# Loads in another order, nine expert splits on GpSimd, and masked keys counted while a mask is copied

## The chip, the cores and the metric

The kernel runs on the 8 cores of one Trainium2 chip, each core with two of the sixteen batches and with no exchange between cores. The metric is the device time in microseconds of the slowest core, as the median of several runs. The engines are PE (TensorE), DVE (VectorE), ACT (ScalarE), POOL (GpSimd) and SP (SyncE, which issues DMAs only). DMAs are issued from two queues here: SP's (q1 in the profile) and ACT's (q10). Both are served by the same 16 DMA engines of a core.

## The reference

Cross attention with a gate, then a gated mixture of experts, for 56 tokens a batch against 1500 context tokens:

```python
x = x + tanh(g_xattn) * attention(layernorm(x), ctx, ctx, mask, qw, qb, kw, kb, vw, vb, ow, ob)
    # 16 heads of 8; scores where mask == 0 become -1e9; softmax over the 1500 keys
x = x + tanh(g_ffn) * ffn(layernorm(x), ...)
    # sigmoid gate, top 2 of 8 experts, 128 -> 512 -> gelu -> 128, plus one shared expert;
    # divided by the largest absolute value of the row
```

The mask is a 16 x 56 x 1500 array of integers. A row that is masked everywhere gives equal weights to all its keys.

## The kernel before, in words

A core holds two batches (b = 0, 1) of 56 rows. Each batch's 16 heads are taken as 8 pairs. The keys are projected in fp32 by TensorE (`make_k`, three chunks of 512 columns), and split into an fp16 high and low part: for batch 0 the high part by ACT (`store_k0_hi`) and the low part by DVE (`store_k0_lo`); for batch 1 ACT stores the high part and a full copy (`store_k1`), and POOL takes the difference. The parts are then placed by DMAs in the tile `keys` [partition, batch, pair, key]: rows 0 to 63 hold the four terms of each key (`place_keys`: twelve DMAs for batch 0, three chunks by four terms; four DMAs for batch 1), rows 64 to 127 the mask, as a 0/1 row for each query (`MROW` is 64). The mask rows are the same for each of the 8 pairs, so they are made once, for pair 0, by DVE out of `mask_raw` (`mask_raw == 0`), and copied to the other seven.

**Mask copies before.** In batch 0 pairs 1 and 2 are copied by DVE, pair 3 by ACT, pairs 4 to 7 by one DMA from ACT's queue (`copy_mask`, 750 KB). In batch 1 pairs 1 to 3 go by one DMA (562.5 KB) and pairs 4 to 7 by another (750 KB), both from ACT's queue. ACT also sums the absolute values of each mask row (`sum_mask`), out of which DVE makes `any_row` (is any key allowed?), PE spreads it over the partitions (`spread_any`), DVE makes `any_key`, and the queries are multiplied by it (`weigh_queries`) to give `qrs`, the stationary side of every score product.

**The two attention passes.** The first pass computes each row's largest score. `score_chunk(g)` multiplies one pair by one chunk of keys into one of two PSUM buffers (`ring`), and DVE reads the maximum of it (`read_max(g)`); g runs over 2 batches x 8 pairs x 3 chunks = 48. In the first twelve, g = 0 to 3 read key chunk 0, 4 to 7 chunk 1 and 8 to 11 chunk 2. Between these twelve, PE computes batch 1's keys and both passes' values. `merge_max` and `turn_max` turn the maxima of 12 chunks into a row, which ACT copies (`copy_max`). The second pass has 24 units u: `score_tiles(u)` (8 products, keys on partitions), exponentials on ACT (`probs`), and `weigh_values(u)` two units later; the remaining score chunks are put between them, two or three to a unit, so that g = 24 (the first of batch 1) stands in unit 4 or 5. `divide` and `sum_heads` on DVE and `project` on PE end the attention.

**The weights.** Nine experts (the shared one first) of 512 KB are loaded to four staging buffers by SP. For the first seven ACT multiplies one by 64 in place (`scale_weights`) after the units listed in `SCALE_AFTER`, and POOL splits it in two fp16 parts. A load from the fifth on waits for the split that frees its buffer. The last two (`BY_POOL = 7`) are scaled and split by DVE after its last score chunk, interleaved with `divide(1)`, `sum_heads(2)` and `divide(2)`. After the attention the second layer norm and the nine experts follow.

The order of each engine is written out by hand; semaphores tie the engines. The lines that matter (of the profile): 250 to 253 (SP's first loads), 258 (placement of batch 0), 269 (`late`, constants), 273 (placement of batch 1), 266 (weights), 314 and 315 (batch 1's context and mask, from ACT's queue), 337 (`sum_mask`), 343 (`scale_weights`), 352 (`copy_mask`), 392 (exponentials), 446 (`spread_any`), 509 (`score_chunk`), 542 (`score_tiles`), 562 (`weigh_values`), 577 (`project`), 774 (`read_max`), 811 (mask rows of batch 1), 830 and 833 (DVE's weight splits), 965 and 967 (POOL's).

Of the kernel before, what the change touches and what calls it, by code (L numbers as in the profile page):

```python
# [52 lines left out]
BY_POOL = 7  # L53
# [3 lines left out]
SCALE_AFTER = (4, 7, 9, 12, 14, 17, 19)  # L57
# [25 lines left out]
def constants():  # L83
# [7 lines left out]
    row_mask[MROW:ROWS] = skip  # L91
# [17 lines left out]
def flamingo_kernel(nc, d, out):  # L109
    with ExitStack() as ctx:  # L110
# [177 lines left out]
        def _(act):  # L288
            nc.scalar.dma_start(early[:, 0:FIRST_COLS], d["early"][:, 0:FIRST_COLS]).then_inc(s["first_loaded"], 16)
            nc.scalar.dma_start(early[:, FIRST_COLS:EARLY_COLS],  # L290
# [121 lines left out]
        def _(pe):  # L412
# [76 lines left out]
            def score_chunk(g):  # L489
# [543 lines left out]
```

## Time and profile before

| | us |
|---|---|
| median of 3 runs | 103.57 (103.24 to 103.83) |
| the profiled execution | 103.02 |
| its span (first to last instruction), slowest core | 101.0 |
| around the span | 2.0 |
| spans of the eight cores | 96.3 to 101.0 |
| busy PE, DVE, ACT, POOL | 82.2, 68.6, 57.7, 36.4 |
| DMA traffic of a core | 13.18 MB, of it 7.79 MB read from HBM |

The span leaves out what lies before the first and after the last instruction, 2.0 us. All rows are of core 3 unless another is named; core 3 is one of the two longest. PE is busy for 81% of the span, but the share says little, as the stages have different limits.

### The profile page before, as it was taken

The numbers are of one execution on the slowest core, as the hardware profiler recorded it, in microseconds if no ns is written. First come the engines' busy times: TensorE is split into PE (matmuls) and PEld (weight loads), VectorE is DVE, ScalarE is ACT, GpSimd is POOL, SyncE is SP. The second block draws the span as 40 slices with busy tenths as digits, with TensorE's granted clock in tenths as the row PEclk, the third lists the DMA queues.
The fourth block names the chain that finished last, engine by engine and source line by source line (L and its number), as shares of the span: only waits on it lengthen the run. The fifth ranks groups of instructions, "written<-read, shape, count | busy, mean of one in ns | idle before, by whom it ended". The sixth has DMA issues, their size and how long they took to land.

```text
span 101.0 us, 2630 instructions; the slowest of 8 cores (96.3 to 101.0 us)
## 1 busy us (share of the span) xinstructions
PE 82.2 (81%) x1080; PEld 61.6 (61%) x1080; DVE 68.6 (68%) x153; ACT 57.7 (57%) x102; POOL 36.4 (36%) x35
## 2 busy tenths in 40 slices
PE   5848999069997399969993998999977968999960
PEld 5735788046696254636652675676755947788740
DVE  4611864025699298869993789958975767797962
ACT  0512599404472965477519997799950039999000
POOL 7100004000480028019106989957992000445000
PEclk9999999855799999999999999999999999999999
DMA  2894279999939999999970066345000000000000
GB/s 53 124 281 148 67 168 290 213 261 249 212 80 248 200 204 255 207 255 262 253 271 26 11 208 208 107 135 180 6 0 0 6 0 0 0 6 0 0 0 23
DMA packets 5972, 13.18 MB, mean 130 GB/s; under 512 B 641, under 2 KB 2913, under 8 KB 5962
## 3 DMA queue, kind: packets, MB, share of 16 engines
q1 hardware_dynamic: 4410, 9.20, 37.0%
q10 hardware_dynamic: 1552, 3.83, 15.0%
q8 instruction: 8, 0.13, 0.5%
q14 instruction: 2, 0.02, 0.1%
HBM read 7.79 MB, written 0.06 MB: 78 GB/s over the span
## 4 chain that ended last, share of the span: by engine, by line
PE 36%; DMA 30%; DVE 14%; ACT 7%; POOL 6%; issue 5%; SPq 0%; ACTq 0%
DMA keys<-keys 12%; DMA keys<-k_pair 9%; PE ring L509 6%; PE st L425 5%; DMA ctx_in<-in_ctx 5%; DVE max_part L774 4%; POOL w_pair L967 4%; PE pv L562 4%; PE ring L673 4%; PE st L542 4%; DMA w_raw<-in_w 3%; PE st L656 2%; DVE w_pair L830 2%; ACT hid L407 2%; POOL w_pair L965 2%
## 5 line engine op out<-in xcount | busy, mean ns | idle before, releaser
L774 DVE TENSOR_REDUCE max_part<-ring 112x1 f32<-112x512 f32 (+1 forms) x48 | 31.0, 675 | 12.6 <-PE ring L509 12.5
L392 ACT ACTIVATE probs<-st 128x896 f32<-128x896 f32 x24 | 21.5, 918 | 5.8 <-PE st L542 5.6
L509 PE MATMUL ring<-keys,qrs 121*112 121x512 f16 (+1 forms) x48 | 19.5, 416 | 4.8 <-DMA keys<-k_pair 3.6
L967 POOL TENSOR_TENSOR w_pair<-w_raw,w_pair 128x1024 f16<-128x1024 f32 x7 | 15.8, 2254 | 0.6
L542 PE MATMUL st<-qrs,keys 121*128 121x112 f16 x192 | 13.5, 213 | 1.6 <-ACT probs L392 1.5
L542 PEld LDWEIGHTS st<-qrs,keys 121*128 121x128 f16 x192 | 11.3, 100 | 5.1 <-ACT probs L392 2.3
L562 PE MATMUL pv<-probs,v_ext 128*32 128x112 f32 (+1 forms) x384 | 14.0, 265 | 0.3 <-DVE sums L793 0.3
L965 POOL CAST w_pair<-w_raw 128x1024 f16<-128x1024 f32 x7 | 7.7, 1107 | 12.5 <-ACT w_raw L343 12.5
L509 PEld LDWEIGHTS ring<-keys,qrs 121*112 121x112 f16 x48 | 6.3, 135 | 9.5 <-issue 6.6
L562 PEld LDWEIGHTS pv<-probs,v_ext 128*32 128x32 f32 (+1 forms) x384 | 8.5, 109 | 4.3 <-issue 3.2
L940 POOL TENSOR_TENSOR qrs<-queries,any_key 121x448 f16<-121x448 f16 x3 | 3.1, 1034 | 19.9 <-ACT queries L347 12.9
L343 ACT ACTIVATE w_raw<-w_raw 128x1024 f32<-128x1024 f32 x7 | 7.4, 1054 | 2.7 <-DMA w_raw<-in_w 2.7
L407 ACT ACTIVATE hid<-st,late 128x112 f32<-128x112 f32 x36 | 8.9, 482 | 0.0
L425 PE MATMUL st<-ctx_in,early 128*128 128x256 f32 (+1 forms) x16 | 7.2, 576 | 1.8 <-DMA ctx_in<-in_ctx 1.8
L971 POOL TENSOR_TENSOR hid_pair<-hid,hid_pair 128x448 f16<-128x448 f32 x3 | 3.4, 1147 | 13.1 <-DVE hid_pair L903 13.1
L416 PE MATMUL ring<-ones_h 128*128 128x128 f16 x88 | 7.2, 253 | 1.1 <-DVE ones_h L686 1.1
L416 PEld LDWEIGHTS ring<-ones_h 128*128 128x128 f16 x88 | 6.6, 117 | 1.2 <-DVE ones_h L686 1.1
L949 POOL TENSOR_TENSOR k_pair<-k_raw,k_pair 128x512 f16<-128x512 f32 (+1 forms) x3 | 3.4, 1133 | 10.0 <-ACT k_raw L329 9.9
L656 PE MATMUL st<-xn_pair,w_pair 128*128 128x112 f16 x108 | 6.4, 213 | 0.7 <-ACT hid L407 0.7
L434 PE MATMUL st<-w_v,ctx_in 128*128 128x128 f32 x48 | 6.6, 277 | 0.0
L434 PEld LDWEIGHTS st<-w_v,ctx_in 128*128 128x128 f32 x48 | 6.4, 191 | 0.1
L425 PEld LDWEIGHTS st<-ctx_in,early 128*128 128x128 f32 x16 | 4.5, 297 | 2.9 <-issue 2.2
(131 smaller groups left out, 110.7 us busy)
## 6 DMA issues: line engine op xcount, KB each, us to landing
w_raw<-in_w SPq DMA_DIRECT2D x9, 512.0 KB, 8.2
keys<-keys ACTq DMA_DIRECT2D x2, 750.0 KB, 14.5
keys<-k_pair SPq DMA_DIRECT2D x4, 375.0 KB, 5.9
keys<-k_pair SPq DMA_DIRECT2D x8, 128.0 KB, 9.3
ctx_in<-in_ctx ACTq DMA_DIRECT2D x1, 750.0 KB, 8.0
keys<-keys ACTq DMA_DIRECT2D x1, 562.5 KB, 12.2
ctx_in<-in_ctx SPq DMA_DIRECT2D x2, 256.0 KB, 5.7
keys<-k_pair SPq DMA_DIRECT2D x4, 119.0 KB, 8.4
```

The source lines that it names most:

```text
L392: nc.scalar.activation(probs[:, u % NPROB, :, :], st[:, u % 2, :, 0:UW], ACT.Exp).then_inc(s["exps_done"], 1)
L407: nc.scalar.activation(hid[:, e % NHID, c, :], up_bank(e)[:, c * T:(c + 1) * T], ACT.Gelu, bias=up_bias[:, e * HC + c:e * HC + c + 1], sca ...
L416: nc.tensor.matmul(bank[:, 0:P], ones_h[:, :], ones_h[:, :], start=True, stop=True)
L425: mm = nc.tensor.matmul(bank[:, at:end], w_k, ctx_in[:, b, c * CH + at:c * CH + end], start=True, stop=True)
L434: mm = nc.tensor.matmul(v_bank[b][c][:, j % 4 * D:(j % 4 + 1) * D], ctx_in[:, b, j * P:(j + 1) * P], w_v, start=True, stop=True)
L509: nc.tensor.matmul(ring[0:QW, g % 2, 0:width(c)], qrs[0:ROWS, b, p, :, :].rearrange("r h q -> r (h q)"), keys[0:ROWS, b, p, chunk(c)], sta ...
L542: mm = nc.tensor.matmul(st[:, u % 2, i, QW * p:QW * (p + 1)], keys[0:ROWS, b, HP * f + p, at:at + P], qrs[0:ROWS, b, HP * f + p, :, :].rea ...
L562: mm = nc.tensor.matmul(pv[CW * g:CW * (g + 1), QW * f:QW * (f + 1)], v_ext[0:m, b, j, VW * h:VW * h + CW], probs[0:m, u % NPROB, i, QW * ...
L656: mm = nc.tensor.matmul(up_bank(e)[:, c * T:(c + 1) * T], w_pair[:, e, 0, w, c * P:(c + 1) * P], xn_pair[:, x, :], start=(w == x == 0), st ...
L774: nc.vector.tensor_reduce(max_part[:, b * PAIRS + p, c:c + 1], ring[0:QW, g % 2, 0:width(c)], AX.X, ALU.max).then_inc(s["max_read"], 1)
L965: nc.gpsimd.tensor_copy(w_pair[:, e, :, 0, :], w).then_inc(s["w_hi_done"], 1)
L967: nc.gpsimd.tensor_tensor(w_pair[:, e, :, 1, :], w, w_pair[:, e, :, 0, :], ALU.subtract).then_inc(s["w_split"], 1)
```

## The change

Six things, all in the first 80 us:

1. SP's queue starts with batch 0's context instead of the tokens; the tokens are loaded from ACT's queue. Batch 1's context (750 KB) goes from ACT's queue, where it was issued in the middle of the first stage, to SP's queue, right behind the first mask. Batch 1's mask (375 KB) goes to SP's queue behind the twelve placements of batch 0. The first expert's weights are loaded ahead of batch 1's placements instead of behind them.
2. The mask is no longer summed from `mask_raw`. ACT's copy of one pair of the mask rows counts the masked keys with the same instruction (`count_masked`): pair 3 in batch 0, pair 1 in batch 1, whose pair 1 therefore leaves the DMA (375 KB stay, pairs 2 and 3). `row_mask` now holds NK = 1500 where it held 1, and `any_row` is `row_mask > masked`.
3. In batch 0 this copy and the DMA of pairs 4 to 7 stand ahead of ACT's second and third key part. In batch 1 all three `store_v` stand between the count and the issue of the DMA of pairs 4 to 7.
4. PE's work beside the first twelve score chunks moves back by two: the last chunk of batch 0's values goes beside g = 0 and 1 (it was ahead of g = 0), batch 1's keys beside 2 to 7, its values beside 8 to 13. `spread_any(1)` goes from ahead of g = 12 to behind g = 15, into another PSUM bank.
5. DVE makes batch 1's mask rows behind `read_max(7)` (it was 10), and its `any_row` one chunk later than before, behind 12.
6. POOL splits all nine experts, ACT scales all nine (after units 2, 6, 8, 10, 12, 14, 16, 18, 21), and DVE's two splits are gone.

```diff
-BY_POOL = 7
-SCALE_AFTER = (4, 7, 9, 12, 14, 17, 19)
+SCALE_AFTER = (2, 6, 8, 10, 12, 14, 16, 18, 21)
...
-    row_mask[MROW:ROWS] = skip
+    row_mask[MROW:ROWS] = NK * skip
...
+        any_bank = (pv[:, 0:S], misc[:, UW:UW + S])
...
         def _(sp):
-            sp.dma_start(x_tok[:, :], d["x"]).then_inc(s["x_loaded"], 16)
             sp.dma_start(ctx_in[:, 0, 0:CH], d["ctx"][0, :, 0:CH]).then_inc(ctx0_loaded[0], 16)
             sp.dma_start(ctx_in[:, 0, chunk(1)], d["ctx"][0, :, chunk(1)]).then_inc(ctx0_loaded[1], 16)
             sp.dma_start(mask_raw[MROW:P, 0, :], d["mask"][0, :, :]).then_inc(mask_loaded[0], 16)
+            sp.dma_start(ctx_in[:, 1, 0:NK], d["ctx"][1, :, :]).then_inc(ctx1_loaded, 16)
...
+            sp.dma_start(mask_raw[MROW:P, 1, :], d["mask"][1, :, :]).then_inc(mask_loaded[1], 16)
             sp.dma_start(late[:, :], d["late"]).then_inc(s["late_loaded"], 16)
+            load_weights(0)
             for part in range(2):
                 sp.wait_ge(s["k1_lo_made" if part else "k1_hi_made"], NCH)
                 for r in (part, part + 2):
                     sp.dma_start(keys[r:MROW:NTERM, 1, :, 0:NK], k_pair[:, 1, part, :]).then_inc(k1_placed, 16)
 
-            load_weights(0)
...
         def _(act):
             nc.scalar.dma_start(early[:, 0:FIRST_COLS], d["early"][:, 0:FIRST_COLS]).then_inc(s["first_loaded"], 16)
+            nc.scalar.dma_start(x_tok[:, :], d["x"]).then_inc(s["x_loaded"], 16)
...
-            nc.scalar.dma_start(ctx_in[:, 1, 0:NK], d["ctx"][1, :, :]).then_inc(ctx1_loaded, 16)
-            nc.scalar.dma_start(mask_raw[MROW:P, 1, :], d["mask"][1, :, :]).then_inc(mask_loaded[1], 16)
...
-            def sum_mask(b):
-
-                act.wait_ge(mask_loaded[b], 16)
-                if b:
-                    act.wait_ge(s["abs_done"], b)
-                nc.scalar.activation(mask_size[MROW:ROWS, :], mask_raw[MROW:ROWS, b, :], ACT.Abs,
-                                     accum_out=mask_abs[MROW:ROWS, b:b + 1]).then_inc(s["abs_done"], 1)
+            def count_masked(b, p):
+
+                act.wait_ge(s["mask1_made" if b else "mask0_made"], 1)
+                nc.scalar.activation(keys[MROW:ROWS, b, p, 0:NK], keys[MROW:ROWS, b, 0, 0:NK], ACT.Copy,
+                                     accum_out=masked[MROW:ROWS, b:b + 1]).then_inc(s["mask_counted"], 1)
...
+            copy_mask(1, 2, HP, mask1_copied[0])
+            count_masked(1, 1)
+            for c in range(NCH):
+                store_v(1, c)
+            copy_mask(1, HP, PAIRS, mask1_copied[1])
...
                 if g == CHUNKS:
                     pe.wait_ge(k1_placed, 64)
-                    pe.wait_ge(mask_copied[1], 16)
+                    pe.wait_ge(mask1_copied[0], 16)
+                    pe.wait_ge(s["mask_counted"], B)
...
             for g in range(HALF_CHUNKS + 2):
                 score_chunk(g)
...
+                beside(g)
                 if g == HALF_CHUNKS - 1:
                     pe.wait_ge(s["any_done"], 1)
-                    keep_clock(8, pv)
+                    keep_clock(4, pv)
                     turn_max(0)
-                    spread_any(1)
             pe.wait_ge(s["v_stored"], NCH * B)
-            keep_clock(6, st[:, 1, 1, :])
+            keep_clock(4, st[:, 1, 1, :])
...
+                if u == 0:
+                    spread_any(1)
...
-                if g == 10:
+                if g == 7:
                     dve.wait_ge(mask_loaded[1], 16)
                     nc.vector.tensor_scalar(keys[MROW:P, 1, 0, 0:NK], mask_raw[MROW:P, 1, :], 0.0, None,
                                             ALU.is_equal).then_inc(s["mask1_made"], 1)
-                if g == HALF_CHUNKS - 1:
+                if g == HALF_CHUNKS:
                     make_any_row(1)
...
-            for e in range(BY_POOL):
+            for e in range(NE):
                 w = w_raw[:, e % STAGED, :, :]
                 pool.wait_ge(s["w_scaled"], e + 1)
                 nc.gpsimd.tensor_copy(w_pair[:, e, :, 0, :], w).then_inc(s["w_hi_done"], 1)
```

Three places of the order show what stands where. The first is the start of ACT's program, from the first key part on; before:

```order
L306 ACTIVATE k_pair<-st,early 128x512
L312 ACTIVATE q_pair<-q_raw 128x112
L313 ACTIVATE ident_half<-early 128x128
L314 DMA ctx_in<-in_ctx 128x1500
L315 DMA mask_raw<-in_mask 64x1500
L306 ACTIVATE k_pair<-st,early 128x512
L337 ACTIVATE mask_size,mask_abs<-mask_raw 57x1500
L347 ACTIVATE queries<-ring 64x448
L306 ACTIVATE k_pair<-misc,early 128x476
L347 ACTIVATE queries<-ring 64x448
L362 ACTIVATE keys<-keys 57x1500
L352 DMA keys<-keys 64x4x1500
```

and now:

```order
L308 ACTIVATE k_pair<-st,early 128x512
L314 ACTIVATE q_pair<-q_raw 128x112
L315 ACTIVATE ident_half<-early 128x128
L335 ACTIVATE keys,masked<-keys 57x1500
L350 DMA keys<-keys 64x4x1500
L308 ACTIVATE k_pair<-st,early 128x512
L345 ACTIVATE queries<-ring 64x448 x2
L308 ACTIVATE k_pair<-misc,early 128x476
```

The two loads are gone from here, and the copy with its DMA stands ahead of the second key part. The second place is SP's queue, now:

```order
L250 DMA ctx_in<-in_ctx 128x512
L251 DMA ctx_in<-in_ctx 128x512
L252 DMA mask_raw<-in_mask 64x1500
L253 DMA ctx_in<-in_ctx 128x1500
L258 DMA keys<-k_pair 16x8x512 x8
L258 DMA keys<-k_pair 16x8x476 x4
L269 DMA mask_raw<-in_mask 64x1500
L270 DMA late<-in_late 128x574
L266 DMA w_raw<-in_w 128x1024
L275 DMA keys<-k_pair 16x8x1500 x4
L277 DMA pick_down<-in_pick_down 41x1152
L266 DMA w_raw<-in_w 128x1024 x8
```

Batch 1's context is now ahead of all twelve placements of batch 0, and its mask behind them. The third place is DVE behind its last score chunk; before, with the experts' splits L830 and L833:

```order
L830 TENSOR_SCALAR w_pair<-w_raw 128x2x512
L833 SCALAR_TENSOR_TENSOR w_pair<-w_raw,w_pair 128x2x512
L799 RECIPROCAL misc<-misc 128x56
L802 TENSOR_TENSOR attn<-sums,misc 128x56
L788 TENSOR_SCALAR own_pv<-pv,late 128x56
L793 SCALAR_TENSOR_TENSOR sums<-pv,late,own_pv 128x56
L830 TENSOR_SCALAR w_pair<-w_raw 128x2x512
L833 SCALAR_TENSOR_TENSOR w_pair<-w_raw,w_pair 128x2x512
L799 RECIPROCAL misc<-misc 128x56
L802 TENSOR_TENSOR attn<-sums,misc 128x56
```

Now only the four small kinds are left there (L796, L799, L785 and L790 of the changed program), with nothing between them.

## Rows read from the trace of the kernel before

**Rows 1.** Span and mean granted clock (1.0 is 2.4 GHz) of core 1.

```profile
core 1: 96.4 us, clock 0.993
```

**Rows 2.** Timeline of core 3, first stage: start us, us, engine, line [idle before <-releaser].

```profile
2.12 0.57 SPq L253 DMA_DIRECT2D mask_raw<-in_mask  x1
10.31 0.34 ACTq L314 DMA_DIRECT2D ctx_in<-in_ctx  x1
14.64 0.66 ACTq L352 DMA_DIRECT2D keys<-keys  x1
21.20 0.64 PE L509 MATMUL ring<-keys,qrs 121*112 121x512 f16 x1 [3.61 <-DMA keys<-k_pair]
22.44 0.58 SPq L269 DMA_DIRECT2D late<-in_late  x1
```

**Rows 3.** Core 1, timeline of PE: score chunks g = 0, 4 and 7, first unit.

```profile
17.93 0.39 PE L509 MATMUL ring<-keys,qrs 121*112 121x512 f16 x1 [1.52 <-DMA keys<-k_pair]
...
21.61 0.42 PE L509 MATMUL ring<-keys,qrs 121*112 121x512 f16 x1 [0.90 <-DMA keys<-k_pair]
...
23.56 0.38 PE L509 MATMUL ring<-keys,qrs 121*112 121x512 f16 x1
...
32.84 0.57 PE L542 MATMUL st<-qrs,keys 121*128 121x112 f16 x8
```

**Rows 4.** Stretches of core 3: busy us of five engines, granted clock, DMA share, GB/s.

```profile
5.00:10.00 5.00, 3.18 (x8) 2.33 (x9) 0.80 (x4) 1.10 (x2) 0.00 (x0) 1.00 0.74 220
12.00:14.00 2.00, 2.00 (x16) 1.91 (x16) 0.95 (x3) 1.95 (x4) 0.00 (x0) 1.00 0.41 45
18.00:20.00 2.00, 0.00 (x0) 0.00 (x0) 0.00 (x0) 0.79 (x2) 0.00 (x0) 0.90 1.06 216
22.00:24.00 2.00, 2.00 (x6) 1.33 (x5) 1.27 (x2) 0.00 (x0) 0.00 (x0) 0.50 1.07 263
```

**Rows 5.** DMA issues of core 3: KB each, median us from issue to landing.

```profile
keys<-k_pair SPq DMA_DIRECT2D x4, 375.0 KB, 5.9
ctx_in<-in_ctx ACTq DMA_DIRECT2D x1, 750.0 KB, 8.0
mask_raw<-in_mask SPq DMA_DIRECT2D x1, 375.0 KB, 8.1
late<-in_late SPq DMA_DIRECT2D x1, 287.0 KB, 6.5
```

**Rows 6.** Core 3, timeline around g = 12: batch 1's mask until the first unit.

```profile
31.34 0.94 DVE L811 TENSOR_SCALAR keys<-mask_raw 64x1500 f16<-64x1500 int32 x1
33.02 1.45 ACT L337 ACTIVATE mask_size<-mask_raw 57x1500 f16<-57x1500 int32 x1 [1.96 <-DVE keys L811]
34.90 0.20 PE L446 MATMUL pv<-any_row,ones_h 57*128 57x56 f16 x1 [1.31 <-DVE any_row L718]
36.02 0.57 PE L542 MATMUL st<-qrs,keys 121*128 121x112 f16 x8
```

**Rows 7.** Core 3, weights and end of attention: a row of the page's part 5, then timelines.

```profile
L967 POOL TENSOR_TENSOR w_pair<-w_raw,w_pair 128x1024 f16<-128x1024 f32 x7 | 15.8, 2254 | 0.6
...
52.73 1.06 ACT L343 ACTIVATE w_raw<-w_raw 128x1024 f32<-128x1024 f32 x1 [2.70 <-DMA w_raw<-in_w]
71.12 3.52 ACT L392 ACTIVATE probs<-st 128x896 f32<-128x896 f32 x4
...
72.62 1.94 DVE L833 SCALAR_TENSOR_TENSOR w_pair<-w_raw,w_pair 128x1024 f16<-128x1024 f32 x1
75.28 0.47 PE L577 MATMUL ring<-late,attn 128*112 128x128 f32 x2 [0.69 <-DVE attn L802]
```

**Rows 8.** Core 3, the chain of work that ended last (start us, us): its two longest pieces.

```profile
11.53 9.54 DMA keys<-k_pair
...
32.32 12.17 DMA keys<-keys
```

**Rows 9.** Core 0, timeline of PE: its first unit.

```profile
37.80 0.95 PE L542 MATMUL st<-qrs,keys 121*128 121x112 f16 x8
```

More of the change, by code:

```diff
@@ L353, in copy_mask @@
                                     keys[MROW:P, b, 0:1, 0:NK].to_broadcast([MPAD, p1 - p0, NK])).then_inc(done, 16)
+            count_masked(0, HP - 1)
+            copy_mask(0, HP, PAIRS, mask0_copied)
             store_k0_hi(1)
-            sum_mask(0)
             store_queries(0)
+            store_queries(1)
             store_k0_hi(2)
-            store_queries(1)
-            act.wait_ge(s["mask0_made"], 1)
-            nc.scalar.activation(keys[MROW:ROWS, 0, HP - 1, 0:NK], keys[MROW:ROWS, 0, 0, 0:NK],
-                                 ACT.Copy).then_inc(s["mask0_copied"], 1)
-            copy_mask(0, HP, PAIRS, mask_copied[0])
             for c in range(NCH):
@@ L368, in _ @@
                 store_k1(c)
-            store_v(1, 0)
-            store_v(1, 1)
-            copy_mask(1, 1, HP, mask_copied[1])
-            sum_mask(1)
-            copy_mask(1, HP, PAIRS, mask_copied[2])
-            store_v(1, 2)
+            copy_mask(1, 2, HP, mask1_copied[0])
[3 more added lines that the diff above has]
+            copy_mask(1, HP, PAIRS, mask1_copied[1])
             nc.scalar.activation(tanh_g[:, :], gates[0:T, :], ACT.Tanh).then_inc(s["gates_tanh"], 1)
@@ L444, in spread_any @@
                 else:
-                    pe.wait_ge(s["any_done"], b)
-                nc.tensor.matmul(pv[:, 0:S], ones_h[MROW:ROWS, :], any_row[MROW:ROWS, b, :],
+                    pe.wait_ge(s["k1_stored"], 2)
+                nc.tensor.matmul(any_bank[b], ones_h[MROW:ROWS, :], any_row[MROW:ROWS, b, :],
                                  start=True, stop=True).then_inc(s["any_spread"], 1)
@@ L505, in score_chunk @@
                 if g == HP - 1:
-                    pe.wait_ge(s["mask0_copied"], 1)
+                    pe.wait_ge(s["mask_counted"], 1)
                 if g >= 2:
@@ L825, in _ @@
                     sum_heads(g // HALF_CHUNKS - 2)
-            for i, e in enumerate(range(BY_POOL, NE)):
-                dve.wait_ge(w_loaded[e % STAGED], 16 * (e // STAGED + 1))
-                w = w_raw[:, e % STAGED, :, :]
-                nc.vector.tensor_scalar(w_pair[:, e, :, 0, :], w, W_SCALE, None, ALU.mult)\
-                    .then_inc(s["w_late_hi_done"], 1)
-                dve.wait_ge(s["w_late_hi_done"], i + 1)
-                nc.vector.scalar_tensor_tensor(out=w_pair[:, e, :, 1, :], in0=w, scalar=W_SCALE,
-                                               in1=w_pair[:, e, :, 0, :], op0=ALU.mult,
-                                               op1=ALU.subtract).then_inc(s["w_late_split"], 1)
-                if i == 0:
-                    divide(1)
-                    sum_heads(2)
-                if i == 1:
-                    divide(2)
+            divide(1)
+            sum_heads(2)
+            divide(2)
             sum_heads(2 * B - 1)
```

72 lines of the change are left out of this document (36 added, 36 removed).

## The prediction

> **What bounds the kernel now.** I read the spans of the cores first. Core 3, the slowest together with core 0, takes 101.0 us (the table) and core 1 takes 96.4 [rows 1], for the same program. The reader is to look for the place where they part. The timelines show it in the first stage: the first score chunk starts at 21.20 on core 3 [rows 2] and at 17.93 on core 1 [rows 3], the first unit of the second pass at 36.02 [rows 6] and 32.84 [rows 3], and at 37.80 on core 0 [rows 9]. From the first unit to the end the three need 65.0, 63.6 and 63.2 us. So the slow cores are slow by what happens before the first unit, and core 3 by 1.8 us more in the units.
>
> The first score chunk waits for a DMA, the placement of batch 0's first keys (3.61 us idle before it) [rows 2]. The last of these pieces, issued at 11.53, took 9.54 us [rows 8], while batch 1's context, issued at 10.31 [rows 2], took 8.0 us to land [rows 5], with batch 1's mask behind it. Between 12 and 14 the DMA moved 45 GB/s, against 220 from 5 to 10 and 216 from 18 to 20 [rows 4]: the core waited for data from memory just as all eight cores asked for the same load. TensorE then has nothing to do, and its granted clock is 0.50 (1.2 GHz) from 22 to 24 [rows 4]. That is the first bound: DMA.
>
> The second wait is before g = 12. ACT can sum batch 1's mask only when it is through with waiting for DVE's mask rows (made at 31.34 + 0.94), needs 1.45 us from 33.02, and PE's `spread_any`, which stands ahead of g = 12, starts at 34.90 [rows 6]. From the mask rows to the first unit PE does little: 3.7 us.
>
> The third: on core 3 the chain goes through the mask copy for batch 1, issued at 32.32 and landing 12.17 us later [rows 8], because batch 1's key pieces and the first weights are ahead of it. The second expert's weights come late for the same reason: ACT waits 2.70 us for them [rows 7], which is most of core 3's extra 1.8 us. The fourth is DVE's second weight split, which ends at 74.56; `divide(2)` stands behind it and PE's `project` waits for that until 75.28 [rows 7].
>
> **The change, part by part.** All positions are for a slow core.
>
> *Loads.* The loads up to the first mask land at 2.12 + 8.1 = 10.2 [rows 2, 5]. Batch 1's 750 KB now follow directly: at 220 GB/s [rows 4] 3.5 us, so 13.7. Behind it are the four pieces of chunk 0, 512 KB, at 216 GB/s [rows 4] 2.4 us, and some 1.5 us until the semaphore is seen (estimate: the first mask's 375 KB landed 8.1 us after its issue [rows 5], some 1.5 more than the 1.7 of its data and the 4.8 of the 1050 KB ahead of it): 17.6. The DMA of mask pairs 4 to 7 is now issued at about 12.3 instead of 14.64 [rows 2], since nothing but the mask rows and one ACT copy stand ahead of it, and it may slow the last piece: issues seem to be served about in the order of issue, as batch 1's copy, issued last, took 12.17 us [rows 8] where the key pieces ahead of it took 5.9 [rows 5]. If half of its 750 KB goes ahead, 1.7 us more. Bounds 17.6 and 21.2; I take 18.9, the early side, because the pieces are issued first. The tokens loaded 0.4 us later cost nothing (their layer norm ends 2.8 us before PE needs it); the same 0.4 us earlier for the context is within the rounding. ACT's copy ahead of `store_k0_hi(1)` delays chunk 1's high part by 2 us; it hides behind the DMA queue, which is then occupied with chunk 0 and the mask until past 18. If that cover were gone it would be 2 us on g = 4.
>
> *Batch 1's mask.* It takes the place of `late`, which was issued at 22.44 and landed 6.5 us later, 28.9 [rows 2, 5]. What the DMA must move until then is 287 KB less, 1.3 us, and the idle DMA time from 10 to 14 is partly filled: 27.2, between 26.0 and 28.0. DVE now asks for it behind `read_max(7)`. With g = 0 at 18.9 and core 1's distance from g = 0 to g = 7, 5.6 us [rows 3], that read ends at 25.2. So the change adds a wait of about 2.0 us on DVE, behind which the reads of g = 8 to 11 are queued, and PE with them (two buffers). Then: mask rows 0.94, four reads at the 0.65 a chunk of g = 4 to 7 [rows 3], the merge 0.2 (estimate, a tenth of a read's width): 30.9. PE turns the maxima and goes on with g = 12 at 31.4 (estimate: 0.5 for eight tiny products and the handover) without waiting for `spread_any`. The last values are now beside g = 13: until 32.6; three short ACT instructions (`store_v`, tanh, `copy_max`) and the handovers, as before from 34.90 + 0.20 to 36.02 [rows 6] and one `store_v` more, 1.6 to 2.0: first unit at 34.6 (between 33.8, had core 1's pace held, and 36.0, no gain). Against 36.02 on core 3 this is **-1.4**, against core 0's 37.80 **-3.2**: the new time hangs on the sum of the DMA traffic, not on each core's luck with one load.
>
> *Units.* Batch 1's copy is 187.5 KB shorter, and is issued at 28.2 instead of 32.32. The weights of expert 0 are 512 KB ahead of batch 1's keys, 2.4 us. Counted in bytes behind the mask's 27.2 less the landing (25.9): 287 + 512 + 1500 + 375 = 2674 KB at 205 GB/s, 13.0 us, and 1.3 to land: 40.2; g = 24 stands in unit 4, at about 40.6. Hidden, by a hair. Pick and expert 1: 604 KB, 43.2, needed after unit 6, about 44.6: the stall of 2.70 us [rows 7] goes, and with it the 1.8 us that core 3's units take longer than core 0's. Late next are experts 2 and 3 (with the second copy, 1774 KB, until 51.8, needed at about 50.8): **+0.4**. On core 3 -1.8 + 0.4, on core 0 +0.4.
>
> *Experts on POOL.* Two more splits: 2.25 each for the difference [rows 7] and at most as much for the fp16 copy ahead of it, so at most 9 us behind the scaling after unit 21, near 73: done by 82 at the latest. The ninth expert's turn comes behind eight others and the second layer norm. Free; if POOL were not done, PE would wait at expert 8. ACT gets two more scalings of 1.06 [rows 7]; of the nine, three instead of two stand in the last eight units, where no score chunks are left and ACT sets the pace: **+1.0**. `divide(2)` no longer waits for DVE: PE's `project` and last `weigh_values` come at the end of the exponentials (71.12 + 3.52 = 74.64) instead of 0.6 (`project`, 75.28) to 1.1 us later [rows 7]: **-1.1**. The count in ACT's copy costs one short read of the accumulator, as `sum_mask` did; `spread_any` behind g = 15 leaves `qrs` of batch 1 at about 39, before 40.6: nothing. Eight fewer clock-keeping matmuls: nothing.
>
> **Sum.** Core 0: 101.0 - 3.2 + 0.4 + 1.0 - 1.1 = 98.1; core 3: 101.0 - 1.4 - 1.4 - 0.1 = 98.1. For the slowest of eight cores, which share the memory in the longer first load, I add 0.7: 98.8. With the 2.02 around the span, 100.8, against 103.02 of the profiled execution: -2.2. That execution was 0.55 below the median of the runs shown (103.57); on that scale the forecast is **101.4**.
>
> **Rivals.** *A, the copy takes turns with the keys.* Batch 1's context with its long rows and the keys' short ones were in flight together on core 3, and the keys hardly moved: 9.54 us for a piece issued at 11.53 [rows 8]. If the mask copy of 3000-byte rows, issued early, shares with pieces of 1024-byte rows, three quarters of the traffic are the copy's until it is through; chunk 0 lands at 19.7 and g = 0 stays at 21.2, with the clock at 0.50 behind it [rows 4] and g = 7 read at 29. Then the first unit comes at 36.9: with the 63.2 of core 0, the +0.3 of the sum and +0.5 for colder products, 100.9 of span, time 103.5. Against it speaks the order of issue, above. The Trainium skill ("DMA: Bandwidth & Descriptors", section "Queues, rings and completion order") says that each DMA engine goes round between the queues that have work, a packet at a time; by that rule rival A is what happens, and the trace agrees as far as the context and the keys go.
>
> *B, weights late.* With nine scalings inside the units, ACT, and PE behind it, waits for each load that is late. If the DMA moves 190 GB/s instead of 205 behind batch 1's mask, expert 3 lands near 55 and each later one behind it; from 51 on, each microsecond is one of the kernel: +3.5, so 104.9. Against it: ACT's stall before was a single one, and the traffic is smaller.
>
> *C, all cores become as core 1,* whose first unit was at 32.84 [rows 3]: the first unit at 33.5, with 63.2, 0.3 and 0.3 for the slowest, makes 97.3 of span, 99.9.
>
> *D, the mask's wait is longer* and eats the whole gain without more: within A's range.
>
> **How the numbers follow.** Forecast 0.55 (100.2 to 102.6), A with D 0.20, B 0.13, C 0.12. The range reaches from C to just past A and leaves out B's far part: 99.5 to 103.9. About 0.5%, or 0.5 us, is what a measurement here can tell from no change: faster than 103.05 are the forecast, C and a little of A, 0.70; within 0.5%, most of A, 0.13; slower, B and the rest, 0.17.
>
> **What would show it.** Right: g = 0 at 18 to 19.8 on every core; an idle DVE of 1 to 3 us waiting for batch 1's mask behind eight reads; no wait of PE for `any_row`; no wait for the second expert; `project` released by an exponential; spans within 3 us of each other. Wrong: g = 0 past 20.5 (A), ACT idle for `w_raw` over 1 us in sum (B), a first unit past 36, or a chain through POOL.

## The result, and the profile after

| | before | after |
|---|---|---|
| median of 20 runs each, on the same chip | 103.65 us | 104.20 us (103.04 to 105.47) |
| ratio of undisturbed runs, 95% interval | | 1.0142 [1.0089, 1.0195] |
| profiled execution, span of the slowest core | 103.02, 101.0 | 104.39, 102.3 |
| spans of the eight cores | 96.3 to 101.0 | 98.7 to 102.3 |
| busy PE, DVE, ACT, POOL of that core | 82.2, 68.6, 57.7, 36.4 | 82.7, 62.8, 58.2, 41.5 |

The change makes the kernel 1.4% slower; 2.1% faster was forecast. Ratios here leave out executions in which one die ran at a lower clock than the other; the medians hold all runs, so the two can differ by about one per cent. By the medians of the table the loss is 0.5%. That it is slower is clear of the noise, how much is not.

The page of the kernel after, core 7: the granted clock and GB/s in 40 slices, and the shares of the chain that ended last.

```profile
PEclk9999557999995579999999999999999999999999
...
GB/s 44 266 207 311 117 172 177 183 196 133 132 242 269 197 204 245 324 274 238 235 38 2 197 115 125 187 208 0 0 6 0 6 0 0 0 6 0 0 0 22
...
PE 55%; DMA 15%; DVE 12%; ACT 7%; issue 4%; SPq 3%; ACTq 1%; DVEq 0%
```

The clock sinks in two places, from 10 to 15 us and from 31 to 36 us. Both stand behind a wait for a DMA, and the chain names the two (start us, us):

```profile
1.66 8.31 DMA early<-in_early
...
23.40 6.96 DMA mask_raw<-in_mask
```

The first wait, timeline of core 7 of the kernel after. `early` holds the constants and query weights.

```profile
10.00 0.42 ACT L301 ACTIVATE place_q<-early 128x256 f16<-128x256 f32 x1 [5.39 <-DMA early<-in_early]
...
10.02 0.45 PE L455 MATMUL st<-early,xn 112*128 112x112 f32 x1 [3.55 <-DMA early<-in_early]
...
12.92 0.94 DVE L743 TENSOR_SCALAR keys<-mask_raw 64x1500 f16<-64x1500 int32 x1
```

The same two instructions and the load on core 7 of the kernel before:

```profile
7.25 0.42 ACT L299 ACTIVATE place_q<-early 128x256 f16<-128x256 f32 x1 [3.12 <-DMA early<-in_early]
...
9.00 0.39 PE L462 MATMUL st<-early,xn 112*128 112x112 f32 x1
...
early<-in_early ACTq DMA_DIRECT2D x1, 184.0 KB, 6.0
```

PE stands idle for 3.55 us before the product that turns the tokens, where before it stood behind key products and never waited. Three stretches of core 7 (columns as in [rows 4]) show what follows on the clock: nothing on PE from 8 to 10, then 0.50 until 16, with PE busy again for 1.6 to 2.0 of each 2 us. Before, core 3 had 1.00 there [rows 4].

```profile
8.00:10.00 2.00, 0.00 (x0) 0.00 (x0) 0.00 (x0) 0.00 (x1) 0.00 (x0) 0.98 0.98 325
10.00:12.00 2.00, 1.61 (x5) 1.26 (x6) 0.56 (x3) 0.99 (x2) 0.00 (x0) 0.50 0.35 131
...
14.00:16.00 2.00, 2.00 (x14) 1.81 (x14) 0.00 (x0) 1.97 (x3) 0.00 (x0) 0.50 0.83 200
```

The second wait, around g = 12, is the answer to [rows 6]: g = 8 with the value products beside it and g = 9, then batch 1's mask rows on DVE, g = 10 held up behind them, its value products and g = 11, then g = 12, the last value part and the first unit.

```profile
26.27 0.41 PE L504 MATMUL ring<-keys,qrs 121*112 121x476 f16 x1 [0.22 <-DMA keys<-k_pair]
26.52 0.61 PE L427 MATMUL st<-w_v,ctx_in 128*128 128x128 f32 x4
26.96 0.37 PE L504 MATMUL ring<-keys,qrs 121*112 121x476 f16 x1
...
30.38 0.94 DVE L808 TENSOR_SCALAR keys<-mask_raw 64x1500 f16<-64x1500 int32 x1 [3.98 <-DMA mask_raw<-in_mask]
...
32.06 0.64 PE L504 MATMUL ring<-keys,qrs 121*112 121x476 f16 x1 [4.28 <-DVE max_part L771]
32.50 1.06 PE L427 MATMUL st<-w_v,ctx_in 128*128 128x128 f32 x4
33.35 0.61 PE L504 MATMUL ring<-keys,qrs 121*112 121x476 f16 x1
...
35.63 0.68 PE L504 MATMUL ring<-keys,qrs 121*112 121x512 f16 x1
...
37.95 0.60 ACT L320 ACTIVATE v_ext<-st 128x512 f32<-128x512 f32 x1 [2.50 <-PE st L427]
...
39.42 0.57 PE L537 MATMUL st<-qrs,keys 121*128 121x112 f16 x8 [0.42 <-ACT qrs L374]
```

DVE waits 3.98 us for the mask, and PE 4.28 us for DVE. Behind that wait the clock is down again, in the columns of [rows 4]:

```profile
32.00:34.00 2.00, 1.94 (x8) 1.82 (x9) 1.23 (x4) 1.98 (x3) 0.00 (x0) 0.50 1.03 197
```

So from g = 10 to 11 takes 1.29 us, where from g = 8 to 9, with the same four value products between them, it took 0.69. On seven of the eight cores the granted clock fell to 0.50 between 28 and 36 us. On core 5 it stayed at 1.00, and there g = 10 to 11 takes 0.69.

The units themselves are near the forecast (`project` no longer waits for `attn`, no wait for weights on this core):

```profile
L341 ACT ACTIVATE w_raw<-w_raw 128x1024 f32<-128x1024 f32 x9 | 9.5, 1052 | 0.0
...
76.46 0.47 PE L572 MATMUL ring<-late,attn 128*112 128x128 f32 x2
```

The cores differ, so what follows is compared by means over the eight cores of one profiled execution of each kernel, read from each core's timeline: the start of a score chunk g or of the first unit, in us. Two kernels have a second trace in the table (a1 is the changed kernel, c3_again is c3), and their rows differ by at most 0.2 us at g = 0 and 0.9 at the first unit. A smaller difference than that between two rows shows nothing by itself.

| kernel | g = 0 | g = 4 | g = 8 | g = 12 | first unit | mean span |
|---|---|---|---|---|---|---|
| before | 19.3 | 23.4 | 27.5 | 33.7 | 34.9 | 98.6 |
| after | 18.9 | 22.9 | 26.3 | 33.8 | 37.3 | 100.3 |
| a1_after_again | 19.1 | 23.0 | 26.6 | 33.0 | 36.4 | 100.0 |
| b2_tokens_late | 20.7 | 24.8 | 29.1 | 35.5 | 36.8 | 100.7 |
| e4_tokens_first | 17.6 | 22.6 | 26.0 | 32.7 | 35.8 | 98.7 |
| e1_ctx_after_early | 18.8 | 23.5 | 27.1 | 33.8 | 36.9 | 100.2 |
| e5_mask_g10 | 19.0 | 23.1 | 26.7 | 31.9 | 35.5 | 99.7 |
| e8_mask_behind_ctx | 19.4 | 23.4 | 26.4 | 31.2 | 34.3 | 97.7 |
| e2_mask_from_act | 19.0 | 24.0 | 27.9 | 32.4 | 35.4 | 99.1 |
| c1_tokens_and_mask | 18.7 | 24.7 | 28.4 | 33.3 | 36.3 | 100.4 |
| e10_copy_late | 18.4 | 24.7 | 28.9 | 34.5 | 37.7 | 101.0 |
| b1_spread_later | 19.9 | 23.8 | 27.8 | 32.3 | 33.5 | 99.0 |
| c3_tokens_and_g10 | 17.4 | 22.3 | 25.3 | 30.1 | 33.7 | 97.7 |
| c3_again | 17.5 | 22.4 | 25.6 | 30.6 | 34.1 | 98.1 |
| c4_scale_later | 17.7 | 22.6 | 25.7 | 30.5 | 34.0 | 97.3 |

After against before: the first stage is 0.5 to 1.2 us ahead until g = 8, loses it by g = 12, and the first unit is 2.5 us late (1.6 in a1). From there to the end it takes 62.9 instead of 63.7 us.

### The profile page after: what moved, and what is told of

It reads as the page before. It is cut to its first block, busy times and chain, and to the rows that moved or that the text cites. A ratio compares the mean times of both kernels' runs of the same rounds, so it can differ in the third digit from the quotient of the medians.

```text
span 102.3 us, 2618 instructions; the slowest of 8 cores (98.7 to 102.3 us)
## 1 busy us (share of the span) xinstructions
PE 82.7 (81%) x1074; PEld 62.4 (61%) x1074; DVE 62.8 (61%) x149; ACT 58.2 (57%) x103; POOL 41.5 (41%) x39
## 3 DMA queue, kind: packets, MB, share of 16 engines
q1 hardware_dynamic: 4506, 10.30, 37.4%
## 4 chain that ended last, share of the span: by engine, by line
PE 55%; DMA 15%; DVE 12%; ACT 7%; issue 4%; SPq 3%; ACTq 1%; DVEq 0%
PE pv L557 11%; PE ring L504 10%; DMA early<-in_early 8%; PE st L537 8%; DMA mask_raw<-in_mask 7%; PE st L427 4%; PE ring L670 4%; SPq L258 3%; DVE max_part L771 3%; PE st L653 2%; ACT hid L400 2%; PE ring L466 2%; PE st L418 2%; PE misc L418 2%; PE pv L670 2%
## 5 line engine op out<-in xcount | busy, mean ns | idle before, releaser
L952 POOL TENSOR_TENSOR w_pair<-w_raw,w_pair 128x1024 f16<-128x1024 f32 x9 | 19.2, 2135 | 0.7
L950 POOL CAST w_pair<-w_raw 128x1024 f16<-128x1024 f32 x9 | 9.3, 1034 | 5.2 <-ACT w_raw L341 5.2
L341 ACT ACTIVATE w_raw<-w_raw 128x1024 f32<-128x1024 f32 x9 | 9.5, 1052 | 0.0
L427 PEld LDWEIGHTS st<-w_v,ctx_in 128*128 128x128 f32 x48 | 8.5, 230 | 0.4
L427 PE MATMUL st<-w_v,ctx_in 128*128 128x128 f32 x48 | 8.4, 313 | 0.0
L320 ACT ACTIVATE v_ext<-st 128x512 f32<-128x512 f32 x6 | 3.6, 602 | 4.8 <-PE st L427 4.8
L335 ACT ACTIVATE keys<-keys 57x1500 f16<-57x1500 f16 x2 | 2.9, 1452 | 6.0 <-DVE keys L808 4.7
L418 PE MATMUL st<-ctx_in,early 128*128 128x256 f32 (+1 forms) x16 | 6.3, 511 | 0.0
(131 smaller groups left out, 103.9 us busy)
```

The source lines that it names most:

```text
L341: nc.scalar.activation(w, w, ACT.Copy, scale=W_SCALE).then_inc(s["w_scaled"], 1)
L418: mm = nc.tensor.matmul(bank[:, at:end], w_k, ctx_in[:, b, c * CH + at:c * CH + end], start=True, stop=True)
L427: mm = nc.tensor.matmul(v_bank[b][c][:, j % 4 * D:(j % 4 + 1) * D], ctx_in[:, b, j * P:(j + 1) * P], w_v, start=True, stop=True)
L950: nc.gpsimd.tensor_copy(w_pair[:, e, :, 0, :], w).then_inc(s["w_hi_done"], 1)
L952: nc.gpsimd.tensor_tensor(w_pair[:, e, :, 1, :], w, w_pair[:, e, :, 0, :], ALU.subtract).then_inc(s["w_split"], 1)
```

## The experiments

Two theories were set against each other. *Tokens*: the tokens in ACT's queue, ahead of `early`, make the whole first chain late. *Mask*: batch 1's mask, last of SP's queue in the first stage and asked for three reads earlier, takes DVE's wait ahead of g = 12. Rivals were batch 1's long rows of context beside `early`, the early mask copy, and nine experts on POOL. All edits are to the changed kernel unless "kernel before" is said; the kernel before was 103.5 to 103.9 us in every series. Each ratio is to the kernel before of the same series; differences between ratios of two series are rougher, as e1 will show.

### The late `early`: what makes it late

**e4_tokens_first.**

```diff
 def _(sp):
+    sp.dma_start(x_tok[:, :], d["x"]).then_inc(s["x_loaded"], 16)
...
 def _(act):
-    nc.scalar.dma_start(x_tok[:, :], d["x"]).then_inc(s["x_loaded"], 16)
```

> The changed kernel with the 56 KB of tokens back at the head of SP's queue. If the late `early` (7 to 8 us to land instead of 5.6) comes from its place behind the tokens in ACT's queue, it lands 1 to 2 us earlier and the first key part with it, ratio 1.00 to 1.01; if it comes from the 750 KB of batch 1's context beside it, nothing moves: 1.010 to 1.018.

102.96 us (102.28 to 104.99, 12 runs), ratio 0.9989 [0.9944, 1.0034]: 1.5% under the changed kernel's ratio (1.3% by the medians), from one line. g = 0 comes 1.3 us earlier, the first unit 1.5. `early` lands 5.2 us after its issue in the mean of the cores, instead of 7.3. What follows moves with it: batch 1's mask rows start at 27.9 instead of 29.0, so the two theories are not independent.

**e1_ctx_after_early.**

```diff
+    sp.wait_ge(s["early_loaded"], 16)
     sp.dma_start(ctx_in[:, 1, 0:NK], d["ctx"][1, :, :])
```

> The changed kernel, but SP waits for the second part of `early` (identity, query weights) before it issues batch 1's context. Theory T1 (the 750 KB of long rows starve ACT's queue: `early` landed at 10.0 instead of 6.8 in the profiled cores, and every first step hangs on it): the first key part is stored at 8.5 to 9.3 as before, the load of `early` takes under 6 us, the kernel gains 1 to 2 us on the changed one, so a ratio to the kernel before of 0.995 to 1.005. Rival T2 (only the wait for batch 1's mask counts, since DVE stands at g = 7 whatever comes first): the start is earlier but the mask lands when it did and the ratio stays at 1.014.

103.64 us (12 runs), ratio 1.0004 [0.9956, 1.0052]. ACT still waits 4.0 us for `early` in the mean of the cores (4.4 in after, 2.4 in before), g = 0 doesn't move and the mean span is 100.2: batch 1's context is not what makes `early` late. The ratio is lower than after's by 1.4%, and 0.8% by the medians, which the profiled execution doesn't show; I leave that open. It also says how far ratios of two series can be compared: an edit that moves little in the trace shows about as much as e4. What carries the first theory is therefore the trace of e4 and the next run, which is compared with the kernel before directly.

**b2_tokens_late**, the same line in the kernel before, alone.

> The kernel before with one line moved: the tokens are loaded from ACT's queue, between the two parts of `early`. If the place of the tokens costs by itself, `early` lands about a microsecond later than before (the first high key part ends about 10.0 instead of 8.9) and the median is 0.5 to 1.5 us above the kernel before. If it costs only beside batch 1's context of 6000-byte rows in the other queue, the first high key part moves by less than 0.5 us and the median is within 0.5 us of the kernel before.

104.98 us (6 runs), ratio 1.0112 [1.0059, 1.0164]: the first theory. Moving 56 KB costs 1.1% by itself. Every start in the table is 1.3 to 1.9 us later than in before. The DMA issues of three kernels (KB, median us to landing) show the trade: core 3 of this one, then core 7 of after, then core 3 of c3_tokens_and_g10, where the tokens are back on SP's queue.

```profile
ctx_in<-in_ctx SPq DMA_DIRECT2D x2, 256.0 KB, 4.3
...
early<-in_early ACTq DMA_DIRECT2D x1, 184.0 KB, 6.2
...
x_tok<-in_x ACTq DMA_DIRECT2D x1, 56.0 KB, 5.7
```

```profile
ctx_in<-in_ctx SPq DMA_DIRECT2D x2, 256.0 KB, 3.3
...
early<-in_early ACTq DMA_DIRECT2D x1, 184.0 KB, 8.3
...
x_tok<-in_x ACTq DMA_DIRECT2D x1, 56.0 KB, 3.9
```

```profile
ctx_in<-in_ctx SPq DMA_DIRECT2D x2, 256.0 KB, 6.2
...
early<-in_early ACTq DMA_DIRECT2D x1, 184.0 KB, 5.4
```

In these rows the context comes 2 to 3 us earlier, and `early` 1 to 3 us later, where ACT, PE and DVE all wait for it. In the mean of the eight cores `early` takes 5.3 us in before, 6.9 in b2 and 7.3 in after, and its first use on ACT starts at 6.5, 8.6 and 9.1. The tokens too land late enough (5.7 us after issue on core 3 of b2) that on three of its eight cores PE waits for the layer norm instead. The Trainium skill ("DMA: Bandwidth & Descriptors", section "Queues, rings and completion order") lets each DMA engine go round between its queues, a packet at a time; by that rule 56 KB put ahead of `early` in one queue hold it up by themselves and by the other queue's turns. The trace agrees in kind: SP's 256 KB pieces land earlier and `early` later, by more than the 0.3 us that 56 KB take at 220 GB/s. In size, an estimate: 56 KB are 112 rows of 512 bytes, and as many rows of 2 KB from SP's queue make 280 KB in all, 1.3 us at 220 GB/s [rows 4]; with the 0.45 us of later issue that is 1.7, against 2.1 (b2) and 2.6 (after) measured on ACT. The rest is not accounted for. No run puts the tokens behind `early` in ACT's queue, so the turns between the queues are argued, and only the cost of the tokens' place is shown.

### The mask's wait

**e5_mask_g10**: DVE asks for the mask where it did before.

```diff
-                if g == 7:
+                if g == 10:
                     dve.wait_ge(mask_loaded[1], 16)
```

> The changed kernel, but DVE asks for batch 1's mask behind its eleventh read as before (g = 10), not behind the eighth. If the 3 to 4 us between g = 8 and g = 11 are a wait of three reads for a mask that lands late, those reads go ahead of it and 1 to 2 us come back, ratio 0.995 to 1.008. If the wait only moves (the twelfth read and the merge hang on it then), the ratio stays within 1.008 to 1.018.

103.70 us (12 runs), ratio 1.0008 [0.9936, 1.0079]: 1.3% under after by the ratios, 0.5% by the medians, which is no more than e1 shows. g = 12 comes 1.9 us earlier (1.1 against a1). From the first unit to the end it takes 64.2 us instead of 62.9, so part is given back, and the mean span is only 0.6 less. Asking for the data before it was there is a loss, with the load in the same place; how large it is alone, this run doesn't settle. c3 below measures the same edit on top of e4: 0.9826 and 0.9872 against 0.9989.

**e8_mask_behind_ctx**: the mask's load right behind batch 1's context on SP's queue, ahead of the twelve placements.

> The changed kernel, but batch 1's mask is loaded on SP's queue right behind batch 1's context, ahead of the twelve placements. The wait of DVE for it goes (3 to 4 us); chunk 0 of the keys lands 1.7 us later (375 KB at 220 GB/s), g = 0 at 20.5 to 21.5 instead of 19.1 on the mean. Net 1 to 2 us earlier than the changed kernel at the first unit, ratio 0.99 to 1.005.

102.84 us (100.44 to 105.55, 12 runs), ratio 0.9988 [0.9923, 1.0053]. In its trace the first unit is 3.1 us earlier and the spans are within 1.6 us of each other, but that is the fastest of its 12 executions, 100.44 us, 1.7 below the next; its row in the table is not a typical one. **e2_mask_from_act** (the load issued from ACT's queue, behind `ident_half`) gave 103.07 us (6 runs, no ratio):

> The changed kernel, but batch 1's mask is issued from ACT's queue where it was before (after `ident_half`), instead of from SP behind the twelve placements. T2: DVE's wait of 4 us behind the eighth read goes, chunk 0 of the keys lands 1.5 us later, the first unit comes 2 to 3 us earlier than in the changed kernel, ratio 0.985 to 0.995. T1: the first steps are as late as in the changed kernel and the gain is under 1 us, ratio 1.005 to 1.014.

### Two repairs together

**c1_tokens_and_mask** (e4 with e8) and **e6_both** (e1 with e2).

> The changed kernel with the tokens back at the head of SP's queue and batch 1's mask right behind batch 1's context. Each of the two alone brought 1.5%. If they are independent (one is the start of the chain, the other a wait behind g = 7), they add: first unit at 33 to 34 on the mean, ratio 0.975 to 0.99. If both only shorten the same stretch, ratio 0.99 to 1.00.

104.18 us (6 runs, no ratio): the gains don't add. g = 4 comes at 24.7, 2.0 later than in e4. With the tokens first, the 375 KB of mask stand ahead of chunk 1's key pieces at a time when these are already wanted. Why e8, with a later start, has g = 4 at 23.4 all the same stays open; one is a fast execution of its kernel and the other, 104.84 us, is not, so a part of it can be chance.

> Both edits: batch 1's context waits for `early`, and batch 1's mask is issued from ACT's queue. If the two costs add, the first unit is at 33 to 35 on every core and the ratio 0.965 to 0.98; if they cover each other, the ratio is that of the better of the two alone.

104.68 us (12 runs), ratio 1.0085 [1.0037, 1.0134], g = 4 at 25.5: the same again.

**c3_tokens_and_g10** (e4 with e5): neither repair brings a load into the first stage.

> The changed kernel with the tokens back at the head of SP's queue and DVE asking for batch 1's mask behind g = 10 again. If the two repairs add where no load is moved into the first stage, 104.2 - 1.2 - 0.5 to 1.0: 102.0 to 102.5, the fastest so far, with the first unit near 35. If they don't add (all repairs end in the same DMA traffic), 103.0 to 103.7, with the time back in waits for batch 1's key pieces or for an expert's weights in units 4 to 12.

101.99 us (100.96 to 103.56, 7 runs), ratio 0.9826 [0.9788, 0.9864]; once more, beside c4, 102.04 (13 runs), 0.9872 [0.9789, 0.9954]. The two effects add within the noise: 1.5% and 1.3% under the changed kernel's 1.0142 would be 0.986. The median of c3, 102.0, lies inside the band of the forecast (100.2 to 102.6). Core 3, its slowest: the stretches that answer to 8 to 12 us above, the mask rows without a wait, the first unit.

```profile
8.00:10.00 2.00, 1.63 (x6) 1.05 (x5) 0.28 (x1) 0.69 (x1) 0.00 (x0) 1.00 1.11 229
10.00:12.00 2.00, 2.00 (x8) 1.17 (x7) 1.31 (x4) 0.50 (x2) 0.00 (x0) 1.00 0.91 237
...
29.51 0.98 DVE L808 TENSOR_SCALAR keys<-mask_raw 64x1500 f16<-64x1500 int32 x1
...
35.17 0.57 PE L537 MATMUL st<-qrs,keys 121*128 121x112 f16 x8 [0.40 <-ACT qrs L374]
...
48.94 1.06 ACT L341 ACTIVATE w_raw<-w_raw 128x1024 f32<-128x1024 f32 x1 [1.76 <-DMA w_raw<-in_w]
```

Its last row is the next bound: ACT waits 1.2 to 2.5 us for weights on every core.

**c4_scale_later**: c3 with `SCALE_AFTER = (2, 7, 9, 11, 13, 15, 17, 19, 21)`.

> As c3_tokens_and_g10, with the nine experts scaled after units 2, 7, 9, 11, 13, 15, 17, 19 and 21. If ACT's wait of 1.2 to 2.5 us for the second expert's weights is on the path, most of one unit (1.65 us) is taken out of it: 101.0 to 101.6, and the time from u6 to u12 falls from 10.3 to about 9.5. If the later experts' scalings then stand beside the last units, where ACT sets the pace, it is given back there: 101.8 to 102.5, with a longer stretch from u18 to the layer norm.

101.21 us (99.9 to 102.52, 6 runs), ratio 0.9813 [0.9641, 0.9985]; the wait sinks to 0 to 1.5 us, unit 6 to 12 takes 9.3 instead of 10.3, 12 to 18 9.1 instead of 9.8, and unit 18 to the second layer norm 14.8 instead of 14.0. Faster than the kernel before; against c3 the intervals overlap. It is the fastest median.

> c3_tokens_and_g10 once more, as the base of c4_scale_later and to see whether it beats the kernel before a second time: 101.5 to 102.5, ratio 0.978 to 0.988. If its first result was the luck of one chip, 103 or more.

> The changed kernel itself, once more and beside the two others. If the 1.4% of its first comparison stands, 104.0 to 104.9 with a ratio of 1.005 to 1.02. If that was the luck of one chip, a ratio within 0.5% of 1, and the repairs that gave 1.4% against it gave less.

The changed kernel once more: 104.15 us (6 runs, no ratio), mean span 100.0. Its median was again above before's 103.76, by 0.4%; that doesn't settle the size of the loss better than the first comparison.

### The other parts

**e10_copy_late**: `copy_mask(0, HP, PAIRS, mask0_copied)` moved behind `store_k0_hi(2)`.

> The changed kernel with this one edit alone: the DMA of mask pairs 4 to 7 of batch 0 issued behind the third key part. With taking turns: g = 0 and g = 4 earlier by 1 to 2 us on the mean. Since DVE then waits for batch 1's mask anyway, the time stays (ratio 1.008 to 1.018) if that wait covers the gain, and falls to 1.00 if the mask lands earlier too.

105.19 us (6 runs), ratio 1.0220 [1.013, 1.031]. g = 0 gains 0.5 us and g = 4 loses 1.8. Core 7 of it, then of after: g = 4 waits for chunk 1's pieces, which share the DMA with the copy.

```profile
25.08 0.67 PE L504 MATMUL ring<-keys,qrs 121*112 121x512 f16 x1 [3.58 <-DMA keys<-k_pair]
```

```profile
23.30 0.42 PE L504 MATMUL ring<-keys,qrs 121*112 121x512 f16 x1 [1.46 <-DMA keys<-k_pair]
```

So the early copy looks right: it uses the DMA while chunk 1 isn't split yet. By time alone it isn't shown, as the interval overlaps after's. **c2_copy_late_too** (the same edit on c1):

> As the kernel before it, and the DMA of mask pairs 4 to 7 of batch 0 is issued behind ACT's third key part and the queries (as in the kernel before the change), not right behind the mask rows. If the copy takes turns with the placements of keys (rival A of the prediction), chunks 0 and 1 land 1 to 3 us earlier (g = 0 before 18.5, g = 4 before 22 on the mean) and g = 12, which needs the copy, is not later: ratio 0.965 to 0.985. If the order of issue protects the keys, nothing moves.

104.23 us (12 runs), ratio 1.0054 [0.9997, 1.0111]: nothing gained over c1.

**e7_loads_undone**: the tokens on SP, batch 1's context and mask on ACT's queue as before, the rest changed.

> The changed kernel with three loads put back: the tokens first on SP's queue, batch 1's context and mask issued from ACT's queue behind `ident_half`. Kept: the counting copy, expert 0's weights ahead of batch 1's keys, the work beside the chunks, all experts on POOL. Theory L (the order of the loads is what costs; the rest of the change gains what was forecast for it): the spread of the cores' first chunk comes back (17.7 to 21.4), no wait for the mask, first unit 1 to 2 us ahead of the kernel before on the same kind of core, ratio 0.975 to 0.99. Rival W (ACT's copy ahead of the second key part and the values moved beside g = 12 and 13 cost too): ratio 0.995 to 1.01.

104.80 us (7 runs), ratio 1.0191 [1.0100, 1.0281]. g = 0 is at 21.0 in the mean, and on core 7:

```profile
24.13 0.65 PE L504 MATMUL ring<-keys,qrs 121*112 121x512 f16 x1 [6.85 <-DMA keys<-k_pair]
```

The kernel before has g = 0 at 19.3. The early copy is the likely cause, as it now stands in one queue with the context and the mask, ahead of the last key pieces; no run moves the copy alone here, so that is argued. The copy's new place seems to need the context's new place.

**e3_experts_alone**: the kernel before with nine experts on POOL and the new `SCALE_AFTER`.

> The kernel before with the part on the experts alone: all nine scaled by ACT after units 2, 6, 8 ... 21 and split by POOL, none by DVE. By the prediction +1.0 for ACT's third scaling in the last units and -1.1 for `divide(2)` cancel, and the second expert's scaling now stands at unit 6, earlier than its weights land: ratio 0.995 to 1.01. Rival: the loads are served so late here that ACT waits longer at units 6 and 8 than before, ratio 1.01 to 1.03.

105.95 us (6 runs), ratio 1.0253 [1.0186, 1.0320]. The slowest core:

```profile
L343 ACT ACTIVATE w_raw<-w_raw 128x1024 f32<-128x1024 f32 x9 | 9.5, 1053 | 5.3 <-DMA w_raw<-in_w 5.3
...
53.45 1.06 ACT L343 ACTIVATE w_raw<-w_raw 128x1024 f32<-128x1024 f32 x1 [3.90 <-DMA w_raw<-in_w]
```

ACT waits 2.1 to 5.3 us for weights on every core, where before it waited at most 2.7. This part needs the part that loads the first weights ahead of batch 1's keys.

**b1_spread_later**: the kernel before with batch 1's mask rows behind g = 7 and `spread_any(1)` behind g = 15.

> The kernel before with the order of the mask work alone: DVE makes batch 1's mask rows behind g = 7, `any_row` one chunk later, and `spread_any(1)` stands behind g = 15 in another bank. All loads as before, so the mask is there when asked for. The stretch from g = 11 to g = 12 falls from 4.1 us to 2, the rest stays: ratio 0.975 to 0.985. Rival: g = 12 then waits for something else (the DMA of mask pairs 4 to 7, qrs), ratio 0.99 to 1.00.

104.39 us (12 runs), ratio 0.9977 [0.9903, 1.0051]; the median is 0.9% above the kernel before's 103.51, so no gain either way. From g = 11 to 12 it takes 1.6 instead of 4.1 us and the first unit is 1.3 earlier, but the first six units take 12.0 instead of 10.8: PE waits for batch 1's keys, and ACT up to 3.4 us for weights. The late loads take the gain back.

## Why the prediction was wrong

Forecast 101.4, faster; it is 104.2, outside the range of 99.5 to 103.9.

1. **"The tokens loaded 0.4 us later cost nothing": failed.** The term was taken from the issue time of the tokens alone (0.45 us), and its cover from the layer norm. What stood behind the tokens in ACT's queue was not priced: `early` lands 7.3 us after its issue in the mean, instead of 5.3 (8.3 and 6.0 on core 7). Cost, by e4, 1.3 to 1.5%, and 1.1% alone (b2). "The same 0.4 us earlier for the context is within the rounding" is the other half of the same miss.
2. **g = 0 at 18.9 (17.6 to 21.2): came out, 18.9 in the mean, but from the wrong terms.** The half of the copy that I let ahead of the last piece (1.3 after rounding) costs 0.5 (e10). The late `early` put 1.3 in its place; without it g = 0 is at 17.6 (e4), the lower bound. On five cores it was within the 18 to 19.8 named, on cores 4 and 5 earlier (17.11, 17.76), on core 6 at 20.40.
3. **Batch 1's mask lands 27.2 (26.0 to 28.0), a DVE wait of about 2.0: failed, mis-sized.** It takes the place of `late` in SP's queue, is issued at 22.5 to 23.4 and takes 5.1 to 7.0 us more, about as long as `late` (6.5 on core 3). Subtracting 287 KB from the traffic ahead moved nothing. SP issues the last eight placements in a row, for 6.8 to 8.2 us, and the mask stands behind them. DVE's mask rows start at 29.0 in the mean (30.38 on core 7), 1.8 later than forecast; the waits are 1.7 to 4.3 us, 2.8 in the mean. Of the 1.8, 1.1 goes when the tokens are put back (e4, mask rows at 27.9): the first failed step is part of this one. The request's cost alone is 0.5 to 1.3% by e5, and 1.2 to 1.6% on top of e4 by c3.
4. **From the mask rows to g = 12, 4.2 us: 4.8** in the mean. The reads were priced at 0.65 a chunk, taken from a stretch at full clock. Behind PE's wait of 1.6 to 4.3 us the granted clock is 0.50 on seven cores, and a chunk takes 1.29 there instead of 0.69. The forecast had a colder clock in rival A only. **g = 12 to the first unit, 3.2: 3.6.** Terms 3 and 4 make 1.8 + 0.6 + 0.4 = 2.8, and 34.6 + 2.8 = 37.4, against 37.3 measured for the first unit. That is the whole miss of 2.8 us in the time. The gain of not waiting for `any_row` is there: g = 11 to 12 takes 2.0 us less.
5. **The units: right in the main.** To the end of the span, -1.5 was forecast on core 3 and +0.3 on core 0; it is -2.2 and -0.3, and -0.8 in the mean. "No wait for the second expert" came out on six cores only. Of the five that waited 0.4 us or more before, cores 0, 3 and 4 no longer do, core 5 waits 0.5 instead of 0.4, and core 6 1.6 instead of 0.4. The third scaling costs 0.7 (units 12 to 18; 1.0 forecast), the end of attention gains 0.8 (unit 18 to the second layer norm; 1.1 forecast), `project` follows the exponentials. "Hidden, by a hair" was a fair word for the weights: once the start is 3.7 us earlier (c3), the stall is back on every core.
6. **Spans within 3 us:** 3.6.

Of the rivals, A priced the wrong transfer: if turns between the queues decide, it is at `early`, not at the keys (g = 0 was not at 21.2). In e7 g = 0 is at 21.0, as A would have it, with the cause argued only. D is what happened, a mask wait that eats the gain and is longer than the forecast's; I had put it inside A's range without working out its size. B didn't happen here, and did in e3.

## What to carry to other kernels

A small load moved "because it isn't urgent" must be priced by what stands behind it in its new queue, and by the start it gives the other queue, not by its own need. Don't move a request for data ahead of other work on an in-order engine unless the load moves with it, and check that the load doesn't push out the pieces wanted next. A bundle of edits can hold two that cost and hide several that gain: with the two that cost taken back, the rest of the change is worth 1.3 to 1.7% here (c3, twice). And a wait on PE costs more than its length: price the products behind it at the lower clock too.

## What the hardware showed that I had not expected

- 56 KB moved to the front of 184 KB made it land 1.6 us later in the mean (b2 against before), on an otherwise equal set of loads.
- A wait of 3.55 us of PE at the start was followed by 6 us at a granted clock of 0.50 though PE was busy again for 1.6 to 2.0 of each 2 us.
- Behind PE's second wait the clock fell on seven cores and not on core 5, where PE had waited 3.24 us; core 2 had waited 1.89 us, and its clock fell.
- DVE's mask rows took 0.94 us in most kernels, but 1.70 on the cores of e8, where they ran beside POOL's difference for the keys. Core 4 of e8, DVE and then POOL (two differences, 1.45 each; 1.13 on core 4 of after):

```profile
27.41 1.70 DVE L808 TENSOR_SCALAR keys<-mask_raw 64x1500 f16<-64x1500 int32 x1
```

```profile
27.16 2.90 POOL L934 TENSOR_TENSOR k_pair<-k_raw,k_pair 128x512 f16<-128x512 f32 x2 [2.73 <-ACT k_raw L329]
```
